# Smaller units in the instruction order of a four-stream graph-attention and transformer kernel

**Profiler page.** One profiled execution on the slowest core, in us unless ns is written; L12 is line 12 of the kernel. 1 busy time (PEld: TensorE's weight loads), 2 busy tenths in 40 slices (PEclk: granted clock), 3 DMA queues, 4 the chain that ended last, 5 costly groups with the idle time before them and its releaser, 6 DMA issues.

```text
span 586.3 us, 21390 instructions
## 1 busy us (share of the span) xinstructions
PE 503.9 (86%) x9126; PEld 359.8 (61%) x9126; DVE 468.8 (80%) x1149; ACT 383.5 (65%) x632; POOL 340.4 (58%) x375
## 2 busy tenths in 40 slices
PE   4978896789899798878999997868989998987997
PEld 1555564557677476545766766655657876755585
DVE  5688999789877659989856869989897678799861
ACT  5785755457666799654758976254578578784752
POOL 4888766453545855757537656366353668763340
PEclk9999997789699799888999999688789999999899
DMA  8805241130323324742412242421031444323030
GB/s 290 309 26 148 62 122 32 45 90 6 101 68 102 85 81 126 167 114 49 124 55 62 73 113 72 105 60 23 22 95 41 106 108 138 100 78 88 11 108 36
DMA packets 40397, 53.38 MB, mean 91 GB/s; under 512 B 5872, under 2 KB 31216, under 8 KB 40304
## 3 DMA queue, kind: packets, MB, share of 16 engines
q1 hardware_dynamic: 39840, 51.14, 31.0%
q10 hardware_dynamic: 432, 0.88, 0.4%
q0 software_dynamic: 32, 0.01, 0.3%
HBM read 39.68 MB, written 2.88 MB: 73 GB/s over the span
## 4 chain that ended last, share of the span: by engine, by line
PE 43%; DVE 31%; ACT 9%; issue 7%; POOL 7%; DMA 1%; ACTq 0%; DVEq 0%; POOLq 0%
PE work L1124 9%; PE work L1114 9%; DVE prob L901 6%; PE work L1051 4%; PE work L1078 3%; DVE stats L925 3%; PE work L1058 3%; PE work L1014 2%; DVE work L946 2%; DVE mx L893 2%; PE work L1090 2%; DVE prob L886 2%; PE work L1022 2%; DVE x L949 2%; POOL xm L666 2%
## 5 line engine op out<-in xcount | busy, mean ns | idle before, releaser
L764 ACT ACTIVATE xn<-x,nmr,rstd 128x128 f32<-128x128 f32 x192 | 79.0, 484 | 47.6 <-POOL nmr L659 47.5
L1114 PE MATMUL work<-xm,w_layer 128*128 128x256 f32 (+1 forms) x240 | 95.6, 526 | 8.9 <-POOL xm L666 8.0
L666 POOL TENSOR_TENSOR xm<-turned_in,mod 128x256 f32<-128x256 f32 x96 | 57.5, 620 | 70.0 <-DVE turned_in L940 70.0
L1124 PEld LDWEIGHTS work<-w_layer,prob 128*128 128x128 f32 x704 | 81.9, 192 | 11.6 <-ACT prob L769 7.8
L1124 PE MATMUL work<-w_layer,prob 128*128 128x128 f32 x704 | 85.6, 278 | 2.1 <-ACT prob L769 1.9
L755 ACT ACTIVATE prob<-prob 128x640 f32<-128x640 f32 (+1 forms) x64 | 57.0, 897 | 43.1 <-POOL prob L649 32.2
L657 POOL TENSOR_TENSOR rstd<-veps,neg_half 128x4 f32<-128x4 f32 x48 | 48.8, 1016 | 55.2 <-DVE veps L932 55.1
L769 ACT ACTIVATE prob<-work,first 128x512 f32<-128x512 f32 x88 | 59.1, 687 | 33.1 <-PE work L1114 32.6
L901 DVE STREAM_TRANSPOSE prob<-prob 128x1024 f32<-128x1024 f32 x64 | 77.7, 1229 | 3.2 <-ACT prob L755 3.2
L946 DVE TENSOR_TENSOR work<-work,keys_gate 128x512 f32<-128x512 f32 x48 | 33.4, 696 | 54.3 <-PE work L1124 44.0
L1078 PEld LDWEIGHTS work<-vbd,prob 128*32 128x32 f32 x4096 | 46.9, 118 | 34.4 <-issue 20.6
(11 more groups left out here) (135 smaller groups left out, 977.6 us busy)
## 6 DMA issues: line engine op xcount, KB each, us to landing
keys_gate<-gates SPq DMA_DIRECT2D x192, 128.0 KB, 3.2
vbd<-v_ev SPq DMA_DIRECT2D x128, 72.0 KB, 2.5
keys_gate<-in_adj SPq DMA_DIRECT2D x8, 704.0 KB, 7.9
turned_in<-in_x_tok SPq DMA_DIRECT2D x8, 256.0 KB, 2.9
out_x<-x SPq DMA_DIRECT2D x8, 256.0 KB, 2.1
turned_in<-in_x_feat SPq DMA_DIRECT2D x7, 256.0 KB, 3.2
w_layer<-in_weights SPq DMA_DIRECT2D x2, 768.0 KB, 13.1
prob<-in_modw SPq DMA_DIRECT2D x1, 768.0 KB, 11.0
```

The lines of the kernel that those rows point to most:

```text
L666: pool.tensor_tensor(turned_out[:, ts], as_seqs(xm0[s][:])[:, ts], shift[:, ts].unsqueeze(3).broadcast_to([P, T // 2, BT, S]), ALU.add).th ...
L764: act.activation(xn[s][:, t], x[s][:, t], ACT.Identity, scale=rstd[s][:, t:t + 1], bias=nmr[s][:, t:t + 1]).then_inc(xn_ready[s], 1)
L1114: last = pe.matmul(bank(s, f"h{j}.{u}")[:, at], w[UP[j]][:, 0, u * D:(u + 1) * D], xm[s][:, at], start=True, stop=True)
L1124: last = pe.matmul(bank(s, f"y{a}")[:, t * D:(t + 1) * D], hT[s][u][:, t * P:(t + 1) * P], w[DOWN[a]][:, u], start=(u == 0 and t == 0), st ...
```

**Old kernel.**

| | before |
|---|---|
| median of 3 runs | 582.96 us (581.28 to 583.39) |
| span of the profiled execution | 586.3 us |
| PE busy | 503.9 us (86%), 9126 matmuls |
| DVE busy | 468.8 us (80%) |
| ACT busy | 383.5 us (65%) |
| POOL busy | 340.4 us (58%) |
| chain that ended last, by engine | PE 43%, DVE 31%, ACT 9%, issue 7%, POOL 7% |
| mean granted clock of TensorE | 0.927 |

**Computes.**

```python
# layer 0, for d in (0, 1); kv = the first 20 tokens, 16 heads of 8 features
self_feat = concat([x, where(row_zero, 0, cond)]) @ W_self.T + b_self
aff = einsum('bnhd,bmhd->bnhm', qh, kh) / sqrt(8)
aff = where(adj.sum(-1) > 0, aff, -9e15) + (adj @ w_bias + b_bias)
output += einsum('bnhm,bmf->bnhf', softmax(aff), kv) . Wout + bout
x = x + relu(output)
# layers 1 to 3, blocks of two kinds (scale, shift, gate from the condition)
def attn(x):                       # causal in layer 1, full in layer 3
    xm = layernorm(x) * (1 + scale) + shift
    q, k, v = split(xm @ Wqkv)     # 16 heads of 8 features, 32 keys
    return x + gate * (softmax(q k.T / sqrt(8)) v @ Wproj + bproj)
def mlp(x):
    xm = layernorm(x) * (1 + scale) + shift
    return x + gate * (gelu(xm @ W1 + b1) @ W2 + b2)
```

**Modification.** Stages are split into smaller ones. On TensorE the queries and the keys, and the parts of a down projection (one for each 128 hidden columns), become units of their own. On VectorE so do the steps of a graph softmax (edges added, maximum), of a token softmax (maximum, subtraction), of the division (reciprocal, product), of the statistics (bn_stats, bn_aggr, the two reductions that give mean and variance), of the gated residual (product with the gate, sum), and of the edge terms. On ScalarE queries, keys and the masked copies of the keys are units of their own, on GpSimd the reciprocal root (rstd) and its product with the mean (nmr). The instructions, their operands and the semaphores between engines stay as they are, and the order within one chunk on one engine stays nearly the same. All five order tables are replaced. Of the tables only the first line of TensorE's is shown here.

```diff
+def keys_of(a):
+    return [("queries", a), ("keys", a), ("expand", a)]
+
+
+def graph_softmax(a):
+    return [("scores", a), ("edged", a), ("top", a), ("lower", a), ("exp", a)]
+
+
+def token_softmax(a):
+    return [("scores", a), ("top", a), ("lowered", a), ("exp", a)]
+
+
 def list_stages():
-    stages = [("rowsum", 0), ("self", 0), ("keys", 0), ("vals", 0), ("scores", 0), ("softmax", 0), ("lower", 0), ("scores", 1),
-              ("softmax", 1), ("lower", 1), ("keys", 1), ("xin", 0), ("vals", 1), *by_pair("turn", 0), *by_pair("values", 0),
-              ("divide", 0), ("scores", 2), ("softmax", 2), ("lower", 2), ("scores", 3), ("softmax", 3), ("lower", 3),
-              ("gates", 0), ("self_out", 0),
-              *by_pair("turn", 1), *by_pair("values", 1), ("divide", 1), ("graph_sum", 0), ("graph_out", 0)]
+    stages = [("rowsum", 0), ("self", 0), *keys_of(0), ("vals", 0), *graph_softmax(0), *graph_softmax(1), *keys_of(1),
+              ("xin", 0), ("vals", 1), *by_pair("turn", 0), *by_pair("values", 0), ("recip", 0), ("divide", 0),
+              *graph_softmax(2), *graph_softmax(3), ("gates", 0), ("self_out", 0),
+              *by_pair("turn", 1), *by_pair("values", 1), ("recip", 1), ("divide", 1), ("graph_sum", 0), ("graph_out", 0)]
     for j, (kind, _, hidden, _) in enumerate(BLOCKS):
-        stages += [("stats", j), ("norm", j), ("modulate", j)]
+        stages += [("stats", j), ("aggr", j), ("mean", j), ("rstd", j), ("nmr", j), ("norm", j), ("modulate", j)]
         if kind == "attn":
             a = ATTN_OF_BLOCK[j]
-            stages += [("keys", a), ("base", j), ("vals", a), ("scores", a * PAIRS), ("softmax", a * PAIRS), ("scores", a * PAIRS + 1),
-                       ("softmax", a * PAIRS + 1), *by_pair("turn", a), *by_pair("values", a), ("divide", a), ("gather", j),
-                       ("project", j)]
+            stages += [*keys_of(a), ("base", j), ("vals", a), *token_softmax(a * PAIRS), *token_softmax(a * PAIRS + 1),
+                       *by_pair("turn", a), *by_pair("values", a), ("recip", a), ("divide", a), ("gather", j),
+                       ("project", j), ("gated", j), ("added", j)]
             if a == NATT - 1:
                 stages.append(("next_adj", 0))
         else:
-            stages += [("base", j)] + [("hidden", j * UNITS + u) for u in range(hidden)] + [("down", j)]
+            stages += [("base", j)] + [("hidden", j * UNITS + u) for u in range(hidden)]
+            stages += [("down", j * UNITS + u) for u in range(hidden)] + [("gated", j), ("added", j)]
         if j + 1 < NBLK:
             stages.append(("gates", j + 1))
     return stages + [("store", 0)]
 
 
 STAGES = list_stages()
-EDGES = [("edges", 0), ("edges", 1)]
+EDGES = [("edges", 0), ("edges", 1), ("join", 0), ("across", 0)]
...
-        at = own.index(("stats", NBLK - 1, c)) + 1
+        at = own.index(("nmr", NBLK - 1, c)) + 1
...
 PARTS = {
-    "tensor": ("rowsum", "self", "keys", "vals", "scores", "values", "self_out", "norm", "gather", "project", "hidden", "down"),
-    "vector": ("rowsum", "edges", "softmax", "turn", "divide", "self_out", "graph_out", "stats", "project", "down", "modulate"),
-    "scalar": ("self", "keys", "vals", "softmax", "gather", "norm", "hidden",
-               ),
-    "gpsimd": ("edges", "keys", "lower", "graph_sum", "stats", "modulate", "base"),
+    "tensor": ("rowsum", "self", "queries", "keys", "vals", "scores", "values", "self_out", "norm", "gather", "project", "hidden",
+               "down"),
+    "vector": ("rowsum", "edges", "join", "across", "edged", "top", "lowered", "turn", "recip", "divide", "self_out", "graph_out",
+               "stats", "aggr", "mean", "gated", "added", "modulate"),
+    "scalar": ("self", "queries", "keys", "expand", "vals", "exp", "gather", "norm", "hidden"),
+    "gpsimd": ("edges", "expand", "lower", "graph_sum", "rstd", "nmr", "modulate", "base"),
     "sync": ("vals", "xin", "gates", "next_adj", "next_x", "store"),
...
 MERGE = {
-    "tensor": ("001104041240420102044002033020123032302122121211021021203103130213220023012011313230033020012032"
...
+    "tensor": ("011020102410401040021412040020420233102223130202123232110212310100303113023023202320310113213031"
...
-                if kind == "stats":
+                if kind == "rstd":
                     pool.wait_ge(veps_ready[s], count(c, NBLK, a + 1))
                     pool.tensor_tensor(rstd[s][:], veps[s][:], neg_half[:], ALU.pow).then_inc(rstd_ready[s], 1)
+                if kind == "nmr":
                     pool.wait_ge(rstd_ready[s], count(c, 2 * NBLK, 2 * a + 1))
...
-                if kind == "softmax":
+                    dve.tensor_reduce(flat[:, a], grid, AX_X, ALU.add).then_inc(dve_step[s] if a else count_ready[s], 1)
+                if kind == "join":
+                    own("edges", 1)
+                    dve.scalar_tensor_tensor(out=flat[:, 0], in0=flat[:, 0], scalar=bb, in1=flat[:, 1], op0=ALU.add,
+                                             op1=ALU.add).then_inc(edge_ready[s], 1)
+                if kind == "across":
+                    chain(edge_ready, 2, 1)
+                    dve.transpose(flat[:, 1], flat[:, 0]).then_inc(edge_ready[s], 1)
+                if kind in ("edged", "top", "lowered"):
                     att, pair = divmod(a, PAIRS)
                     n = width(att)
+                    src = work[s][:, :, 0:BT * GH * n].rearrange("p g (q m) -> p g q m", m=n)
+                    dst = prob[s][:, PG * pair:PG * pair + PG, :, 0:n]
+                if kind == "edged":
                     dve.wait_ge(scored[s], count(c, NATT * PAIRS, a + 1))
                     if c < NS and a == 0:
                         dve.wait_ge(cleared, c + 1)
-                    src = work[s][:, :, 0:BT * GH * n].rearrange("p g (q m) -> p g q m", m=n)
-                    dst = prob[s][:, PG * pair:PG * pair + PG, :, 0:n]
+                    if pair == 0:
+                        chain(edge_ready, 2, att + 1)
+                    half = BT // PG
+                    for g in range(PG):
+                        edges = edge[s][:, att, g * half:(g + 1) * half, 0:n].unsqueeze(2)
+                        dve.tensor_tensor(dst[:, g].rearrange("p (b h) m -> p b h m", b=half),
+                                          src[:, g].rearrange("p (b h) m -> p b h m", b=half),
+                                          edges.broadcast_to([P, half, GRAPH_HEADS, n]), ALU.add).then_inc(dve_step[s], 1)
+                if kind == "top":
                     if att < 2:
-                        if pair == 0:
-                            chain(edge_ready, 2, att + 1)
-                        half = BT // PG
-                        for g in range(PG):
-                            edges = edge[s][:, att, g * half:(g + 1) * half, 0:n].unsqueeze(2)
-                            dve.tensor_tensor(dst[:, g].rearrange("p (b h) m -> p b h m", b=half),
-                                              src[:, g].rearrange("p (b h) m -> p b h m", b=half),
-                                              edges.broadcast_to([P, half, GRAPH_HEADS, n]), ALU.add).then_inc(dve_step[s], 1)
-                        own(("added", a))
-                        dve.tensor_reduce(mx[s][:, pair], dst, AX_X, ALU.max).then_inc(dve_step[s], 1)
+                        own("edged", a)
                     else:
-                        top = mx[s][:, pair]
-                        dve.tensor_reduce(top, src, AX_X, ALU.max).then_inc(dve_step[s], 1)
-                        own(("max", a))
-                        dve.tensor_tensor(dst, src, top.unsqueeze(3).broadcast_to([P, PG, BT * GH, n]), ALU.subtract
-                                          ).then_inc(shifted[s], 1)
+                        dve.wait_ge(scored[s], count(c, NATT * PAIRS, a + 1))
+                    dve.tensor_reduce(mx[s][:, pair], dst if att < 2 else src, AX_X, ALU.max).then_inc(dve_step[s], 1)
+                if kind == "lowered":
+                    own("top", a)
+                    dve.tensor_tensor(dst, src, mx[s][:, pair].unsqueeze(3).broadcast_to([P, PG, BT * GH, n]), ALU.subtract
+                                      ).then_inc(shifted[s], 1)
...
-                if kind == "divide":
+                if kind in ("recip", "divide"):
                     half = work[s][:, :, 0:T * H // PAIRS * VW].rearrange("p i (t h v) -> p i t h v", t=T, v=VW)
+                if kind == "recip":
                     await_fill(dve, c, f"O1 a{a}")
                     dve.reciprocal(recip[s][:], half[:, :, :, :, HD]).then_inc(dve_step[s], 1)
-                    own(("recip", a))
+                if kind == "divide":
+                    own("recip", a)
                     dst = o[a % 2 if a < 2 else 0][s].rearrange("p t (i h d) -> p i t h d", i=PAIRS, d=HD)
...
                     chain(x_ready, NBLK + 1, a + 1)
                     for t in range(T):
```

(84 more changed lines are left out.)

24 lines of the change are left out of this document (9 added, 15 removed).

**Outcome.** The kernel now needs 1.3% more time.

The changed kernel takes 589.05 us (median of 7 runs, 587.11 to 605.6); the kernel before, run beside it, 583.51 us (7 runs). The ratio is 1.0133, with a 95% interval from 1.0084 to 1.0182: slower, where 572 us was forecast. (The quotient of the two medians is 1.0095, within that interval.) Executions that came out slower than their kernel's others at a lower clock, here the one of 605.6 us at 0.881, are left out of the ratios and of the mean clocks in this document.

A forecast was written before the change was run, and what follows sets the result against it. Bound by TensorE and all engines' issue order: a fifth of 66 us middle idle time, about 13 us, goes, so 583 - 13 = 570 us, taken as 572 us for possible new in-order waits; range 561 to 586 us.

The forecast's parts named there:

- some 66 us of idle time of TensorE: TensorE's idle time between the first 40 us and last 27 us, in pieces of one to two microseconds.
- a fifth, 13 us: Share of the middle's 66 us of TensorE idle time expected to go as chains releasing TensorE shorten, about 13 us.
- normalised rows and modulated inputs: What TensorE was said to wait behind in the middle of the span, some 66 us in short pieces.
- VectorE's wait for down projections: VectorE stands 44.0 us, up to 8.4 us at once; mostly off the path, since TensorE is busy meanwhile.
- a possible gain inside the 13 us: From 90 to 130 us, steadier TensorE work may lift the clock; counted within the 13 us, no separate size.
- a weak stretch to be won: From 90 to 130 us, TensorE busy 30.67 us at clock 0.79; said to be able to give the most.
- The named other side: In-order engines park before unready units: 0.4 us per block and chunk, 19 us, about 592 us; slower by over 0.5%: 0.18.

**Why the prediction was wrong.**

The main cause of the measured outcome is TensorE's granted clock, with pauses of its instruction supply as the second part. The changed kernel is 1.3% slower than the one before (ratio 1.0133). Its mean clock was 0.909; the kernel before ran at 0.941 to 0.943 in the executions beside the experiments. With its tables and all its work kept, and 85 useless matmuls of 512 columns put into 11 of TensorE's waits, the mean clock rose from 0.909 to 0.951 and the kernel took 574.74 us, 1.2% less than the kernel before and 2.5% less than without them. Of these 2.5%, about 1.5% is put down to the clock: a run of the same tables, with nine units of the product of the attention weights with the values cut to half their instructions, had as many pauses (14.4 us, against 14.8 us) but a clock of 0.912 and a ratio of 1.0029. The other 1% goes with pauses that fell from 22.9 to 14.4 us; it is a bound for them and not their measure, since that run also had 288 matmuls and as many weight loads fewer to do. The shares are differences of middle values whose intervals reach 0.5 to 0.9% to either side. As an estimate, if 0.039 of the clock (0.951 - 0.912) is worth 1.5%, the 0.033 between the changed kernel and the one before (0.942) is worth about 1.3%, which is the whole net loss. The same useless matmuls were not put into the kernel before, so what they would gain there is not known.

Point by point:

- The prediction said that some 66 us of idle time of TensorE lie in the middle and that a fifth, 13 us, would go. For the waits with a name this held: TensorE's idle time other than unnamed pauses fell from 73.2 to 61.2 us, by 12.0 us, some 10 of them in the middle. With the pauses counted in, its idle time did not fall but rose by 1.7 us. The prediction put all 66 us behind normalised rows and modulated inputs; the waits it read came to 13.0 and 8.0 us, 21 of the 66. VectorE's wait for down projections also fell, from 44.0 to 17.0 us; no gain of that size shows in the time, which agrees with the prediction's view that most of it was off the path.
- It counted the clock as a possible gain inside the 13 us ("more steady work there may also lift the clock"). This step failed, and with it the sign. From 40 to 90 us the granted clock went from 1.00 to 0.79, and the time at the half clock from 86 to 119 us in the profiled executions. (The profiled one of the kernel before ran at 0.927, less than its mean of 0.942; by the means the difference is larger, 2 x 0.058 x 582 = 68 against 2 x 0.091 x 589 = 107 us.) The 33 us more at half speed can cost up to 33 / 2 = 16 us where TensorE is what is awaited, and in the changed kernel it more often is: the chain of waits that ended last lies on TensorE for 62% of the span, where it was 43%. The row that warned was there: from 90 to 130 us, TensorE was busy for 30.67 of 40 us at a clock of 0.79. It was read as a weak stretch to be won, not as a penalty that a new order can carry to other stretches; and it was still at 0.79 afterwards, though TensorE was busy there for 34.65 us.
- It took the idle time for which the profile names nothing that was awaited (it ends at "issue") as idle time like any other, and gave its growth no term. It is not like any other: in the changed kernel ten of these twelve pauses, 19.3 of 22.9 us, stand after instruction number 193 + a multiple of 256, and end 1.2 to 1.7 us after a block of 256 instructions has landed. They rose from 9.2 to 22.9 us, 13.7 us more of idle time where 12.0 us had been won. Removing such pauses need not give back their sum: with half the small instructions of the product with the values left out, the kernel before lost all its 9.2 us of them and took 581.46 us, no less than without (ratio 1.0003), and its other waits grew from 73.2 to 86.5 us. The new TensorE table has six units of the product with the values and two of graph scores within 912 weight loads and matmuls (from 352 to 369 us), and there stand three pauses of 1.3, 2.2 and 2.7 us.
- The Trainium skill, "Runtime: NRT & Kernel Launch", section "Instruction fetch mechanics", says that an engine's instructions come in blocks of 16 KiB, 256 instructions, and calls the cost of crossing into the next block mostly hidden. The 72 packets that make up 1.18 MB agree with the size; the pauses of this kernel do not agree with "hidden".
- The named other side, an engine parked before a unit that isn't ready, was not what happened: with half as many small instructions in the product with the values, the new tables are 3% faster than the old ones with the same cut (0.9708 against 1.0003) at equal clocks (0.931 and 0.933), though every engine's order is the new one. That an order can bring such waits is shown too: with some of TensorE's units of the changed kernel moved by a few places, the waits other than the unnamed pauses rose by 13.9 us.
- What the engine did before the clock fell, in the changed kernel: it stood for 2.0 us ahead of the fall at 69.5 us, for 1.8 us ahead of the one at 137.8 us, and for 2.2 us around the one at 359.6 us. Not every standstill was followed by a fall: after the pause of 2.04 us that ended at 46.2 us the clock stayed full until 69.5 us. Filling waits removed the four falls between 100 and 245 us altogether; the longest stretch at the half clock that was left in that run, 17.1 us from 44.0 us on, began within an unnamed pause of 3.15 us. The Trainium skill, "TensorE: Matmul & The Clock Gate", section "HAM oscillation — how this bites in real kernels", ties such falls to gaps in TensorE's work; the run with the filled waits agrees.

What stays open: how many of the falls the pauses themselves start, and how the loss divides between clock and pauses more finely than above. Leaving out half the instructions of nine units of the product with the values, those of the two bursts in which TensorE paused, gave a ratio of 0.9941, against 1.0029 with nine units elsewhere; but the time at the half clock stayed at 107 us, and new pauses came elsewhere. Nor is it shown why stretches at the half clock last 3.4 us in one place and 27.3 us in another. Moving dense units apart in TensorE's table halved the pauses (22.9 to 11.5 us) and the clock was 0.924, but brought 13.9 us of other waits, and its ratio of 1.0203 (1.0081 to 1.0325) is not told apart from 1.0133, so that a cure by order was not found.

**What to carry to other kernels.**

Before a reorder is priced by the idle time that it can win, sum three things for the engine that bounds: waits with a name, unnamed pauses, and the time at the half clock. An order that removes waits can be slower if what remains lies in pieces behind which the clock falls; a few useless matmuls in a bank that is free anyway show in one run whether the clock is a lever (here 2.5% in all, about 1.5% of it the clock's). Count instructions, too: many small weight loads and matmuls in a row can outrun the supply of instructions. Leaving half of them out took the changed kernel from a ratio of 1.0133 to 0.9708 and the kernel before from 1 to 1.0003, so look first at whether the chain of waits lies on that engine; no way to have fewer of them with the right result was tried here.

**What the runs showed of the hardware.**

- TensorE's instructions arrive as packets of 16 KB, here 72. The closest starts of two packets were 3.2 to 3.6 us apart, whichever kernel; in the bursts, where instructions are used up faster, the engine stopped at one and the same place of a block of 256. Such pauses of up to 5.2 us were seen, each over 1.2 to 1.7 us after a block had landed.
- The sum of the pauses moved with small changes elsewhere: 85 added matmuls with their weight loads, and 288 fewer matmuls with as many fewer weight loads in units without pauses, both took it from 22.9 to between 14 and 15 us without being meant to. That they do so by shifting the blocks is the likely reading, not shown by itself.
- At the half clock TensorE can be busy almost all the time and stay there: 25.66 of 27.50 us at 0.50, from 69.5 to 97.0 us of the changed kernel.
- Executions of one and the same kernel differ in the clock and, loosely, with it in time: the changed kernel took 593.51 us at a mean clock of 0.899 and 587.11 us at 0.915 (but also 588.51 us at 0.903 and 594.43 us at 0.908), the kernel with the filled waits 578.05 us at 0.939 and 570.47 us at 0.961.
